# Routing two expert layers by scatters: routed rows sent to their expert's room two tiles at a time, expert outputs sent back to their tokens

### What is the reference?

```python
def ffn(x, Wr, Wg, Wu, Wd):                     # layer 1; layer 0 has no shared expert
    probs = softmax(layernorm(x) @ Wr.T + bias)
    topk_val, topk_idx = top_k(probs, 2)
    w = topk_val / (sum(topk_val) + 1e-9)
    y = einsum('tei,eih->teh', silu(g) * u, Wd)  # g = x Wg, u = x Wu, for each expert
    return sum over the two chosen e of w * y[t, e]  + (silu(x sWg) * (x sWu)) @ sWd
x = x + tanh(g_xattn[n]) * attention_n(layernorm(x), context)
x = x + tanh(g_ffn[n]) * ffn_n(layernorm(x))
```

### What does the change do?

- Row order. Each expert gets a room of 9 blocks in memory. A row's place is its rank within its expert plus the room's start, so it needs no totals over all tiles. Normalisation of a layer's second half goes by pairs of tiles, and transposes, router and ranks of a pair stand between the output products. GpSimd scatters each tile's rows (with two more numbers: twice the token's number, and its best expert) to the two rooms, four scatters a pair.
- SyncE clears one block behind each expert's last row, waits for all scatters, and loads the blocks by plain DMAs at addresses read from a table. The load of block b into one of 8 buffers waits until the outputs of block b-8 have landed.
- VectorE computes each row's target (twice the token, plus which of its two experts this is) from the loaded numbers, and GpSimd scatters each block's outputs there. Unfilled rows go to spare rows.
- After the last block, eight plain DMAs of 256 KB load both outputs of each token.
- In layer 1 all eight shared-expert jobs come before the blocks.
- The reciprocal square root of the normalisation takes fewer steps.

```diff
+ROW = DM + 8
+CAPACITY = TOK // P + 1
...
-XG_RING, YS_RING, CG_RING = 8, 4, 8
+XG_RING, YS_RING = 8, 8
...
-                j.n, j.head, j.blocks = n, (0, 4)[n], NBLK[n]
-                j.all = 2 * j.head + j.blocks
+                j.n, j.head, j.blocks = n, (0, NT)[n], NBLK[n]
...
+            def load_blocks(n):
...
+                rows = sorted_d[n].rearrange("r c -> (r c)").unsqueeze(0)
+                sp.wait_ge(*s.clear_at(1))
+                for e in range(NE[n]):
+                    at_row = sp.value_load(clear_at[0:1, e:e + 1], min_val=0, max_val=NE[n] * CAPACITY * P * ROW)
+                    sp.dma_start(block_rows(rows, at_row), zero_row[:]).then_inc(cleared[n], 16)
+                sp.wait_ge(cleared[n], 16 * (NE[n] + 1))
+                sp.wait_ge(*s.rows_at(1))
+                for k in range(2):
+                    sp.wait_ge(*s.sent[k](16 * NT))
                 for b in range(j.blocks):
...
+                    u, _ = j.landed(b, XG_RING)
+                    if b >= XG_RING:
+                        sp.wait_ge(ys_landed[j.landed(b - XG_RING, YS_RING)[0]], j.landed(b - XG_RING, YS_RING)[1])
+                    at_row = sp.value_load(row_at[0:1, b:b + 1], min_val=0, max_val=NE[n] * CAPACITY * P * ROW)
+                    sp.dma_start(rows_s[:, u, :], block_rows(rows, at_row)).then_inc(xg_landed[u], 16)
...
+            def load_outputs(n):
+
+                j = jobs[n]
...
+                for t in range(NT):
+                    sp.dma_start(CG[t], outputs_d[n][2 * t * P:2 * (t + 1) * P, :].rearrange("(p k) d -> p k d", k=2)
+                                 ).then_inc(cg_landed[t], 16)
 
...
+            def send_rows(n):
+
+                s = ff[n]
+                pool.wait_ge(rows_ready, n + 2)
+                for q in range(NT // 2):
+                    pool.wait_ge(*s.slots(q + 1))
+                    for t in (2 * q, 2 * q + 1):
+                        for k in range(2):
+                            nc.gpsimd.indirect_dma_start(
+                                sorted_d[n], bass.IndirectOffsetOnAxis(slot_i[:, t, k:k + 1].bitcast(U32), 0),
+                                rows_s[:, t, :], None).then_inc(s.sent[k].sem, 16)
...
+            def send_outputs(n):
 
                 j, s = jobs[n], ff[n]
...
                 for b in range(j.blocks):
...
+                    pool.wait_ge(*s.aim(2 * b + 2))
+                    pool.wait_ge(*s.y(j.evictions(b + j.head + 1)))
+                    u, _ = j.landed(b, YS_RING)
...
+                        outputs_d[n], bass.IndirectOffsetOnAxis(target_i[:, b:b + 1].bitcast(U32), 0),
+                        YS[:, u, :], None).then_inc(ys_landed[u], 16)
...
                         last = product(psum[t][:, 0:DM], [PT[:, t, a, p, :] for a in range(2)],
                                        cut(N, slice(None), p), start=(p == 0), stop=(p == HP - 1))
                     last.then_inc(s.o, 1)
...
+                    if t == 2:
+                        transpose_pair(2 * n + 1, 0)
+                    elif t == 3:
+                        router(n, 0)
+                    elif t == 4:
+                        pe.wait_ge(above_ready, 1)
+                        rank(n, 0)
+                    elif t == 5:
+                        transpose_pair(2 * n + 1, 1)
+                    elif t == 6:
+                        router(n, 1)
+                    elif t == 7:
+                        transpose_pair(2 * n + 1, 2)
+                        rank(n, 1)
+                router(n, 2)
+                rank(n, 2)
+                transpose_pair(2 * n + 1, 3)
+                router(n, 3)
+                rank(n, 3)
+                totals(n)
 
             def attention0():
...
+                        pe.wait_ge(*s.slots(NT // 2))
...
+                def slots(r, q):
+
+                    s, nr, tiles = r.s, r.nr, slice(2 * q, 2 * q + 2)
+                    V.tensor_copy(first_of[:, tiles], best_at[:, tiles, 0])
+                    dve.wait_ge(*s.rank(q + 1))
+                    pos = r.pos[:, tiles]
+                    link(V.scalar_tensor_tensor(pos, iota[:, 0:nr].unsqueeze(1).to_broadcast([P, 2, nr]), float(CAPACITY * P),
+                                                psum[RANK_BANK][:, 0:2 * nr].rearrange("p (t e) -> p t e", e=nr), ALU.mult, ALU.add))
+                    link(V.tensor_tensor(r.own[:, tiles], r.cd[:, tiles], pos.unsqueeze(2).to_broadcast([P, 2, 2, nr]), ALU.mult))
+                    with nc.allow_low_precision(reason="whole numbers under 2 ** 24 are exact in both types"):
+                        V.tensor_reduce(slot_i[:, tiles], r.own[:, tiles], AX, ALU.add).then_inc(s.slots.sem, 1)
...
+            def route_and_normalise(n):
+
+                s, r, l = at[n], routing[n], 2 * n + 1
+
+                def added(t):
+                    add_output(s, n, t)
+
+                normalise(l, 0, added)
+                for t in (2, 3):
+                    added(t)
+                    statistics(l, t)
+                r.largest(0)
+                normalise(l, 1)
+                added(4)
+                statistics(l, 4)
+                r.slots(0)
+                added(5)
+                statistics(l, 5)
+                normalise(l, 2)
+                added(6)
+                statistics(l, 6)
+                r.largest(1)
+                added(7)
+                statistics(l, 7)
+                r.slots(1)
+                normalise(l, 3)
+                r.largest(2)
+                r.slots(2)
+                r.largest(3)
+                r.slots(3)
 
...
+                def aim(b):
+                    u, landed = j.landed(b, XG_RING)
+                    dve.wait_ge(xg_landed[u], landed)
+                    V.scalar_tensor_tensor(target[:, b:b + 1], first_of[:, u:u + 1], expert_of[:, b:b + 1],
+                                           token_of[:, u:u + 1], ALU.is_equal, ALU.add).then_inc(s.aim.sem, 1)
+                    dve.wait_ge(*s.aim(2 * b + 1))
+                    V.scalar_tensor_tensor(target_i[:, b:b + 1], target[:, b:b + 1], filled[:, b:b + 1],
+                                           spare[:, b:b + 1], ALU.mult, ALU.add).then_inc(s.aim.sem, 1)
+
...
+                route.block_places()
+                route.filled_rows()
...
+                for up, out, block, mid in j.order():
+                    if up is not None:
+                        hidden(up)
+                    if block is not None:
+                        aim(j.block(block))
+                    if out is not None:
+                        if j.block(out) is None:
+                            add_shared(out)
+                        else:
+                            block_output(out)
```

More of the change, by code:

```diff
@@ L23 @@
 RSQRT_GUESS = 0x5F3759DF
-LN_STEPS = 4 + 12 + 1
+LN_LINKS = 2 + 3 + 4
+LN_TILES = (4, 2, 4, 2)
+LN_STEPS = tuple(tiles + LN_LINKS + 2 for tiles in LN_TILES)
+LN_BASE = tuple(sum(NT // LN_TILES[k] * LN_STEPS[k] for k in range(n)) for n in range(5))
+ROW = DM + 8
+CAPACITY = TOK // P + 1
 BIG = 4.0
@@ L87, in build @@
         W = [sb(f"W{u}", [P, max(PACK0, PACK1)]) for u in range(2)]
-        WF = [sb(f"WF{u}", [P, PACKF]) for u in range(2)]
+        WF = [sb(f"WF{u}", [P, (HALF, PACKF)[u]]) for u in range(2)]
         stats = sb("stats", [P, NT, 6])
@@ L112, in build @@
         extra, inclusive, before = sb("extra", [P, E1]), sb("inclusive", [P, E1]), sb("before", [P, E1])
-        slot = sb("slot", [P, NT, 2])
         slot_i = sb("slot_i", [P, NT, 2], I32)
[L115 to L118, removed]
+        blocks_of, last_row = sb("blocks_of", [P, E1]), sb("last_row", [P, E1])
+        expert_of, passed = sb("expert_of", [P, 32]), sb("passed", [P, 32])
+        started, ended = sb("started", [P, 32]), sb("ended", [P, 32])
+        filled, spare = sb("filled", [P, 32]), sb("spare", [P, 32])
+        target = sb("target", [P, 32])
+        target_i = sb("target_i", [P, 32], I32)
         expert_at = sb("expert_at", [P, 32], I32)
+        row_at = sb("row_at", [P, 32], I32)
+        clear_at = sb("clear_at", [P, E1], I32)
+        zero_row = sb("zero_row", [P, ROW])
         share = sb("share", [P, 5, NT])
@@ L142, in build @@
         rope_s = [kvTrot_s[:, u * NB // 2:(u + 1) * NB // 2] for u in range(2)]
-        xn = qb[:].rearrange("p a (t d) -> p (a t) d", d=DM)
+        rows_s = sb("rows_s", [P, NT, ROW])
+        xn = rows_s[:, :, 0:DM]
+        token_of, first_of = (rows_s[:, :, DM + k].bitcast(I32) for k in range(2))
         xnT = qs
[L147 to L151, removed]
+        YS = qb[:].rearrange("p a (t d) -> p (a t) d", d=DM)
+        CG = [part[:].rearrange("p a (t d) -> p (a t) d", d=DM)[:, 2 * t:2 * t + 2] for part in (qc, qs) for t in range(NT // 2)]
         weights_s = experts_s
@@ L169, in build @@
         out_written = sem("out_written")
[L170 removed]
+        above_ready, rows_ready = sem("above_ready"), sem("rows_ready")
```

(182 more changed lines are left out.)

307 lines of the change are left out of this document (105 added, 202 removed).

### Where does the old version spend its time?

One profiled execution on the slowest core, in us unless ns is written; L12 is line 12 of the kernel. 1 busy time (PEld: TensorE's weight loads), 2 busy tenths in 40 slices (PEclk: granted clock), 3 DMA queues, 4 the chain that ended last, 5 costly groups with the idle time before them and its releaser, 6 DMA issues.

```text
span 556.9 us, 8940 instructions
## 1 busy us (share of the span) xinstructions
PE 457.9 (82%) x2894; PEld 365.9 (66%) x2894; DVE 365.7 (66%) x941; ACT 172.0 (31%) x412; POOL 137.2 (25%) x146
## 2 busy tenths in 40 slices
PE   4599999999999998367994489999899766999900
PEld 4367667766866898345873478888799644777700
DVE  5988889889988945533554637667865474555622
ACT  2134222132322702013540135565541111454300
POOL 4815001101110000065407402221100016551073
PEclk9789999999999999567998669999999767999955
DMA  8302201220221061123535204430048103476243
GB/s 277 105 1 75 76 10 67 75 75 0 75 74 59 16 227 39 38 79 109 146 105 164 67 5 142 123 98 22 1 161 330 38 11 95 138 145 127 77 117 109
DMA packets 27424, 51.48 MB, mean 92 GB/s; under 512 B 5184, under 2 KB 16832, under 8 KB 27392
## 3 DMA queue, kind: packets, MB, share of 16 engines
q1 hardware_dynamic: 23264, 39.79, 21.1%
q0 software_dynamic: 4128, 11.28, 9.0%
HBM read 40.83 MB, written 10.22 MB: 92 GB/s over the span
## 4 chain that ended last, share of the span: by engine, by line
PE 59%; issue 16%; DVE 12%; POOL 7%; DMA 4%; ACT 1%; SPq 0%; POOLq 0%; DVEq 0%
PE ps L862 10%; PE ps L673 8%; PE ps L521 8%; PE ps L523 7%; PE ps L522 7%; POOL qc L502 5%; PE ps L887 5%; PE ps L828 2%; POOL probs L473 2%; PE ps L569 2%; PE ps L621 2%; PE ps L542 1%; PE ps L579 1%; PE ps L872 1%; PE ps L791 1%
## 5 line engine op out<-in xcount | busy, mean ns | idle before, releaser
L486 POOL DMA_INDIRECT qb<-stream_rows,gather_rows x54 | 51.5, 954 | 169.0 <-DVE gather_rows L1400 137.2
L473 POOL TENSOR_TENSOR probs<-probs,rowrec 128x512 f32<-128x512 f32 x28 | 28.7, 1044 | 164.8 <-DVE rowrec L1225 164.8
L862 PE MATMUL ps<-experts_s,ring 128*128 x216 | 61.0, 408 | 5.6 <-issue 5.1
L1187 DVE TENSOR_TENSOR big<-ps,big 128x512 fp32r<-128x512 f32 (+3 forms) x80 | 46.6, 630 | 21.4 <-ACT big L933 21.2
L933 ACT ACTIVATE big<-ps 128x512 fp32r<-128x512 f32 (+3 forms) x80 | 41.1, 563 | 59.2 <-PE ps L579 53.9
L521 PE MATMUL ps<-xs_hi,A_hi 128*128 128x512 f32 x128 | 53.4, 417 | 7.3 <-DVE xs_lo L1182 7.3
L1442 DVE SCALAR_TENSOR_TENSOR silu<-silu,ps 128x128 f32<-128x128 f32 x62 | 17.8, 287 | 57.9 <-ACT silu L1084 35.3
L521 PE MATMUL ps<-big 128*128 128x256 f32 (+3 forms) x172 | 52.3, 304 | 0.0
L523 PE MATMUL ps<-big 128*128 128x256 f32 (+3 forms) x172 | 51.7, 301 | 0.0
L522 PE MATMUL ps<-big 128*128 128x256 f32 (+3 forms) x172 | 51.7, 301 | 0.0
L522 PE MATMUL ps<-xs_lo,A_hi 128*128 128x512 f32 x128 | 51.5, 402 | 0.0
(11 more groups left out here) (142 smaller groups left out, 914.2 us busy)
## 6 DMA issues: line engine op xcount, KB each, us to landing
experts_s<-ffn SPq DMA_DIRECT2D x24, 384.0 KB, 5.8
expert_rows<-G SPq DMA_DIRECT2D x54, 128.0 KB
W<-attn SPq DMA_DIRECT2D x8, 704.0 KB, 4.0
W<-attn SPq DMA_DIRECT2D x8, 672.0 KB, 4.2
W<-attn SPq DMA_DIRECT2D x16, 320.0 KB, 4.3
stream_rows<-qb SPq DMA_DIRECT2D x16, 128.0 KB, 1.8
X<-x SPq DMA_DIRECT2D x4, 256.0 KB, 5.2
out<-X SPq DMA_DIRECT2D x8, 128.0 KB
```

The source lines that it names most:

```text
L473: nc.gpsimd.tensor_tensor(part, part, rowrec[:, 4 * h:4 * h + 4, :].unsqueeze(3).to_broadcast([P, 4, 2, L]), ALU.mult).then_inc(s.p, 1)
L486: nc.gpsimd.indirect_dma_start(XG[:, u, :], None, rows_d[n], bass.IndirectOffsetOnAxis(gather_rows[:, b:b + 1], 0)).then_inc(xg_landed[u], 16)
L862: last = nc.tensor.matmul(psum[GU_BANK + u][:, 0:GU], rows[c], cols[c], start=(c == 0), stop=(c == NCH - 1))
L1187: V.tensor_tensor(dst, src, upper.bitcast(F32), ALU.subtract).then_inc(done, 1)
```

### What were the times without the change?

| what | value |
|---|---|
| median of three runs | 553.74 us (552.26 to 557.35) |
| profiled execution, its own time | 558.75 us |
| span of its trace | 556.9 us |
| TensorE busy | 457.9 us (82%) |
| VectorE busy | 365.7 us (66%) |
| GpSimd busy | 137.2 us (25%) |
| 54 gathers of block rows (L486), GpSimd | 51.5 us, 954 ns each |
| 32 gathers of outputs (L502), GpSimd | 30.6 us, 955 ns each |
| chain that ended last | PE 59%, issue 16%, DVE 12%, POOL 7%, DMA 4% |

### What was predicted before the run?

Bounds: a serial chain before the blocks, TensorE's 1.63 us a block, GpSimd's gathers behind. Tail -21.5, front +5, moved jobs -6, new loop cycle +31: +8.5 us, 562 us, range 540 to 579; faster 0.28, within 1% 0.20, slower 0.52.

### What happened to the run time?

Change in run time: +4.9%.

The changed kernel takes 583.0 us (580.7 to 588.1) beside 556.9 us for the kernel before on the same chip: 1.049 times the time, 95% interval 1.045 to 1.053. It is slower by 26 us.

The account below looks back on a forecast made before the run.

Parts of the forecast that it names:

- the start of the sum: The time of the kernel before, to which the predicted changes, together +8.5 us, were added to give 562 us.
- The main cause: Block loop: a load waits until outputs eight blocks earlier have landed; 38 blocks pay 0.82 us each, +31 us.
- the round trip: Block loop: eviction, scatter, landing, load and aiming take 7.35 us over three blocks, 2.45 us a block against 1.63.
- Its scatter: Within the block loop's cycle: GpSimd's output scatter takes 1.0 us, then its landing 2.3 us, at most 3.0.
- four shared-expert jobs moved from behind the blocks to their front: Jobs moved into the wait before the blocks, claimed to return about 6 us.
- The gain behind the blocks: After the last block: plain output loads replace gathers, 20 us instead of 31.5 in layer 1; both layers together -21.5 us.
- the front: Before the blocks: scatters, landing, clearing writes, a load and interleaved steps cost +5 us on both layers.
- The strongest case named for the other side: Block loop: the round trip fits into about 1.8 us a block, the loop loses some 6 us; kernel 538 us.

### Why the prediction had the direction and missed the size

The prediction was slower, 562 us with a range to 579; measured were 583.0. Of the 21 us between, 3 lie in the start of the sum: it began at 553.7 us, the median of three runs, and ten runs beside the change gave 556.9.

**The main cause was foreseen.** In the changed kernel a block's load waits until the outputs that last used its buffer number, eight blocks earlier, have landed in memory. So eviction, scatter, landing, address read, load, transpose, product and next eviction form a closed round of 7 to 11 us for three or four blocks, and the blocks that wait pass in 2.74 us (layer 0) and 2.53 us (layer 1) instead of 1.64 and 1.68 us in the kernel before. With that one wait replaced by waits for the buffer's own readers the kernel took 554.7 us instead of 583.0, and the blocks of layer 0 passed in 1.62 us with the same scatters. Put alone into the kernel before, whose blocks are gathered and whose outputs are stored in order, the same wait cost 14 us (570.8 against 556.9) without any scatter. So the cost lies in a dependence, not in the scatters.

**The size of the round trip was nearly right.** The prediction took 7.35 us for three blocks (its parts add up to 7.33), 2.45 us a block. Its scatter was too long: GpSimd's 1.0 us was counted on top of the landing, though the gather's 2.7 us in the trace before run from GpSimd's start and hold it already. The scatters of one round in layer 1 landed 2.45 to 2.48 us after GpSimd's start, not 1.0 + 2.3. Wake-up, address read, issue and load took longer (1.0 + 1.7 us in that round, up to 3.1 for the load alone in layer 0, against 2.5 together). By the pace alone, 15 blocks at 1.10 us more and 23 at 0.85, the wait cost 36 us where 31 were forecast. The loops as a whole were put at +25 us, with four shared-expert jobs moved from behind the blocks to their front, and lost 27.8. That they come so near is in part luck: in layer 0 the third output follows the first transpose 5.6 us sooner than before, and 3.8 us of that is TensorE standing still in the kernel before, for no cause that its profile names.

**The gain behind the blocks was right.** Eight plain loads in place of sixteen gathers in each layer: -21.5 us were forecast for both, -19.3 came.

**The step that failed is the front.** The prediction put +5 us on the stretch before the blocks, in both layers together. From the first addition of an output product to the first block's transpose it cost +17.4. Three parts of that:

- Routing steps between the output products hold the products up by 3.0 us in each layer: from the first to the last addition of a product 23.9 us instead of 20.9. That was named, with no price of its own, and no run took the steps out.
- The writes of zeros that clear a block behind each expert's rows were named in passing and had no price either. Each costs the queue about 1.06 us, with an address read from a table ahead of its issue (0.52 us at a fixed address); eight take 8.7 us and sixteen 16.9. In layer 0 they end after the last row scatter has landed. With the same writes moved into the queue's idle time, at addresses fixed for this input, the first block follows the last product 4.2 and 2.8 us sooner, and the kernel took 574.9 us (567.8 to 578.8).
- In layer 1 another 4 us remain even then (33.3 against 28.9 us). The timeline of the changed kernel shows TensorE idle for 6.6 us before the first shared-expert activation is there, while VectorE works out the tables of the blocks and the weights; in the kernel before, the same pause is 4.0 us. Another part is no loss but moved work: TensorE runs the first products of seven shared-expert jobs in this stretch (28 matmuls) where those of four (16) stood before. No run isolated either part.

```profile
455.22 0.48 PE L872 MATMUL ps<-ident,hid 128*128 128x128 f32 x1 [4.00 <-DVE hid L1447]
```

```profile
474.59 0.47 PE L929 MATMUL ps<-ident,experts_s 128*128 128x128 f32 x1 [6.60 <-DVE experts_s L1518]
```

These are TensorE's rows in the kernel before and in the changed one.

With both found causes taken away (the buffer freed early, the writes in idle time at fixed addresses) the kernel took 541.5 us, 0.972 of the kernel before. The strongest case named for the other side, a round trip that keeps within about 1.8 us a block (538 us), did not happen in the change itself: a block took 2.74 and 2.53 us. The 541.5 us come near it by another way, for there the round trip is not shortened but no longer waited for.

### What carries over to other kernels?

When a buffer's reuse is tied to the landing of something written much later, write down the whole round and divide it by the number of items in between: eight buffers sound like many, but with five steps between a block's transpose and its output only three or four blocks' time was left for two transfers. Tie a load to the last reader of its own buffer, not to the end of the item's life. Price every small DMA with a computed address by its place in an in-order queue: 24 of them (8 + 16) were 26 us of issuing, of which 7 us showed in the front of the blocks. At fixed addresses the same writes cost nothing that was seen where the queue had been idle, and held up the first attention by 12 us where they stood ahead of its weights.

### What did the runs show of the hardware?

A plain DMA at an address read from a table occupied the issuing queue about 1.06 us (16 in 16.9 us), one at a fixed address 0.52 us in the idle queue (24 writes in 12.4 us) and 0.49 us ahead of the weights (16 in 7.87 us). Of the eleven indirect scatters of 128 rows of 1 KB in the changed kernel's chain, six had landed 2.38 to 2.56 us after GpSimd began them, the others 2.9 to 4.0 us. An indirect gather of the same size took little more: 2.68 us in the kernel before (begun at 240.14) and 2.75 us in the kernel before with the changed wait, both counted from GpSimd's start. The Trainium skill, "DMA: Bandwidth & Descriptors", section on the anatomy of one DMA on the GpSimd path, gives a fixed cost of about 2.0 us plus the bytes over 436 KB per us; an estimate from that page for 131 KB is 2.3 us. The shortest scatters, 2.4 us, agree with it within 0.1 us; the longer ones do not.
